# Block rows of a mixture of experts transposed by VectorE in 32x32 squares instead of by TensorE

## The diff under test

The rows are loaded as four DMAs, one for each quadrant of 32 partitions, in pieces of 64 columns (256 bytes), so that partition 32p+k holds, of each row 32j+k, the columns 64p to 64p+63. One VectorE transposition of 128x512 in 32x32 squares then gives the columns on partitions and rows along the free axis. The contraction index lies in another order over partitions (64p+32c+i instead of 128c+p), and W1 is loaded in that same order, in two DMAs. The token number and gates come in a DMA of their own. The high and low parts are computed from the transposed tile in SBUF instead of PSUM. TensorE has no transpositions of rows left; its matmuls read the rows in runs of 32 columns.

```diff
@@ -910,6 +910,8 @@
     NI = -(-NT // U)
     NTH = T // EB
     HM = FC // 2
+    NJ = EB // DT
+    NP = P // DT
     with ExitStack() as ctx:
         def sb(name, shape, dt):
             return ctx.enter_context(nc.sbuf_tensor(name, shape, dt))
@@ -936,12 +938,15 @@
         tab = sb("tables", [1, 2, NT], I32)
         prow = sb("idle_at", [1, E], I32)
         prf = sb("idle_at_f", [1, E], F32)
-        xb = sb("block_rows", [P, 2, ET, ROW], F32)
+        xb = sb("block_rows", [P, 2, NJ, KC, DT], F32)
+        xm = sb("block_marks", [P, 2, ET, ROW - D], F32)
+        xT = sb("block_T", [P, NJ, KC, DT], F32)
+        pad_t = sb("idle_rows", [P, ET, ROW], F32)
         tk = sb("block_tokens", [P, U, ET], I32)
         gt = sb("block_gates", [P, U, ET], F32)
-        pad = xb[:, 1]
-        xh = sb("block_T_hi", [P, 2, KC, EB], F32R)
-        xl = sb("block_T_lo", [P, 2, KC, EB], F32R)
+        pad = pad_t[:]
+        xh = sb("block_T_hi", [P, 2, NJ, KC, DT], F32R)
+        xl = sb("block_T_lo", [P, 2, NJ, KC, DT], F32R)
         sa = sb("silu_a", [P, FC, EB], F32)
         ac = sb("act", [P, FC, EB], F32)
         ah = sb("act_hi", [P, 2, FC, EB], F32R)
@@ -984,9 +989,9 @@
 
             return i * (U * per) + (u * per + (per if done is None else done))
 
-        def n2(i, u):
-
-            return i * (U // 2 * 16) + (u // 2 + 1) * 16
+        def n2(i, u, parts):
+
+            return i * (U // 2 * 16 * parts) + (u // 2 + 1) * 16 * parts
 
         def idle_rows(eng, experts):
 
@@ -1002,7 +1007,12 @@
                 if real(i, u - 2):
                     sp.wait_ge(s_xT, n(i, u - 2))
                     sp.wait_ge(s_meta, n(i, u - 2))
-                sp.dma_start(xb[:, u % 2], xs[bass.ds(r, EB), :].rearrange("(t p) c -> p t c", p=P)).then_inc(s_ld[u % 2], 16)
+                rows = xs[bass.ds(r, EB), :]
+                for p in range(NP):
+                    sp.dma_start(xb[p * DT:(p + 1) * DT, u % 2].rearrange("k j c i -> k j (c i)"),
+                                 rows[:, p * KC * DT:(p + 1) * KC * DT].rearrange("(j k) m -> k j m", k=DT)
+                                 ).then_inc(s_ld[u % 2], 16)
+                sp.dma_start(xm[:, u % 2], rows[:, D:ROW].rearrange("(t p) c -> p t c", p=P)).then_inc(s_ld[u % 2], 16)
 
             def load_w1(i, u):
 
@@ -1010,8 +1020,9 @@
                 if real(i, u - 2):
                     sp.wait_ge(s_w1h, n(i, u - 2, KC))
                     sp.wait_ge(s_w1l, n(i, u - 2, KC))
-                sp.dma_start(w1r[:, u % 2], w1.rearrange("e k n -> (e k) n")[bass.ds(e * D, D), :]
-                             .rearrange("(c p) n -> p c n", p=P)).then_inc(s_w1[u % 2], 16)
+                w = w1.rearrange("e k n -> (e k) n")[bass.ds(e * D, D), :].rearrange("(p c i) n -> c p i n", c=KC, i=DT)
+                for c in range(KC):
+                    sp.dma_start(w1r[:, u % 2, c, :], w[c]).then_inc(s_w1[u % 2], 16)
 
             def first():
                 sp.dma_start(bsp[:], b2.rearrange("e n -> (e n)").rearrange("(p n) -> p n", p=P)).then_inc(s_bl, 16)
@@ -1048,29 +1059,17 @@
                 mm(bank[0][:, 0:E], ones_bf[:], cm[:, GB, :], start=True, stop=True).then_inc(s_cnt, 1)
                 pe.wait_ge(s_b1l, 16)
                 nc.tensor.transpose(bank[5][:, 0:E * 2 * FC], b1r[:], ident[0:E * 2 * FC, 0:E * 2 * FC]).then_inc(s_b1t, 1)
-                to_T(0, 0)
-
-            def to_T(i, u):
-
-                pe.wait_ge(s_ld[u % 2], n2(i, u))
-                if real(i, u - 1):
-                    pe.wait_ge(s_xl, n(i, u - 1))
-                for c in range(KC):
-                    for t in range(ET):
-                        last = nc.tensor.transpose(bank[4][:, c * EB + t * P:c * EB + (t + 1) * P],
-                                                   xb[:, u % 2, t, c * P:(c + 1) * P], ident)
-                last.then_inc(s_xT, 1)
 
             def up(i, u, bk, half, side):
 
                 k = u % 2
                 for m in range(HM):
                     at = side * F + (HM * half + m) * P
-                    dst = bk[:, m * EB:(m + 1) * EB]
+                    dst = bk[:, m * EB:(m + 1) * EB].rearrange("p (j k) -> p j k", k=DT)
                     for c in range(KC):
-                        mm(dst, w1h[:, k, c, at:at + P], xh[:, k, c, :], start=(c == 0), stop=False)
-                        mm(dst, w1h[:, k, c, at:at + P], xl[:, k, c, :], start=False, stop=False)
-                        last = mm(dst, w1l[:, k, c, at:at + P], xh[:, k, c, :], start=False, stop=(c == KC - 1))
+                        mm(dst, w1h[:, k, c, at:at + P], xh[:, k, :, c, :], start=(c == 0), stop=False)
+                        mm(dst, w1h[:, k, c, at:at + P], xl[:, k, :, c, :], start=False, stop=False)
+                        last = mm(dst, w1l[:, k, c, at:at + P], xh[:, k, :, c, :], start=False, stop=(c == KC - 1))
                 return last
 
             def down(i, u, e):
@@ -1101,8 +1100,6 @@
                     if real(i, u - 1):
                         pe.wait_ge(s_ac, n(i, u - 1, FC, HM * (half + 1)))
                     up(i, u, bank[2 * half + 1], half, 1).then_inc(s_g, 1)
-                    if half == 0 and real(i, u + 1):
-                        to_T(i, u + 1)
                 if real(i, u - 1):
                     if isinstance(i, int) and blk(i, u) == 1:
                         pe.wait_ge(s_w2l, E)
@@ -1127,7 +1124,7 @@
                 x_hi(0, 0)
 
             def w1_hi(i, u):
-                act.wait_ge(s_w1[u % 2], n2(i, u))
+                act.wait_ge(s_w1[u % 2], n2(i, u, KC))
                 if real(i, u - 2):
                     act.wait_ge(s_g, n(i, u - 2, 2))
                 for c in range(KC):
@@ -1137,7 +1134,8 @@
                 act.wait_ge(s_xT, n(i, u))
                 if real(i, u - 2):
                     act.wait_ge(s_g, n(i, u - 2, 2))
-                nc.scalar.activation(xh[:, u % 2].rearrange("p c n -> p (c n)"), bank[4][:, :], ACT.Copy).then_inc(s_xh, 1)
+                nc.scalar.activation(xh[:, u % 2].rearrange("p j c k -> p (j c k)"),
+                                     xT[:].rearrange("p j c k -> p (j c k)"), ACT.Copy).then_inc(s_xh, 1)
 
             def silu(i, u, half):
                 act.wait_ge(s_a, n(i, u, 2, half + 1))
@@ -1238,6 +1236,7 @@
                     V.tensor_tensor(w2l[:, sl], w2r[:, e, :], w2h[:, sl].bitcast(F32), ALU.subtract).then_inc(s_w2l, 1)
                 w1_lo(0, 0)
                 dve.wait_ge(s_b1, 1)
+                square(0, 0)
                 meta(0, 0)
                 x_lo(0, 0)
 
@@ -1249,20 +1248,29 @@
 
             def meta(i, u):
 
-                dve.wait_ge(s_ld[u % 2], n2(i, u))
                 if real(i, u - U):
                     dve.wait_ge(s_add, n(i, u - U, 16 * ET))
-                V.tensor_copy(tk[:, u % U, :], xb[:, u % 2, :, TOK].bitcast(I32))
+                V.tensor_copy(tk[:, u % U, :], xm[:, u % 2, :, TOK - D].bitcast(I32))
                 e = dve.value_load(tab[0:1, 0, bass.ds(blk(i, u), 1)], min_val=0, max_val=E - 1)
                 for t in range(ET):
-                    V.tensor_copy(gt[:, u % U, t:t + 1], xb[:, u % 2, t, bass.ds(e + GATE, 1)])
+                    V.tensor_copy(gt[:, u % U, t:t + 1], xm[:, u % 2, t, bass.ds(e + (GATE - D), 1)])
                 V.tensor_copy(b1c[:, u % 2, :], b1T[:, bass.ds(e * (2 * FC), 2 * FC)]).then_inc(s_meta, 1)
 
+            def square(i, u):
+
+                dve.wait_ge(s_ld[u % 2], n2(i, u, NP + 1))
+                if real(i, u - 1):
+                    dve.wait_ge(s_xl, n(i, u - 1))
+                V.transpose(xT[:].rearrange("p j c k -> p (j c k)"),
+                            xb[:, u % 2].rearrange("p j c i -> p (j c i)")).then_inc(s_xT, 1)
+
             def x_lo(i, u):
 
                 dve.wait_ge(s_xh, n(i, u))
-                V.tensor_tensor(xl[:, u % 2].rearrange("p c n -> p (c n)"), bank[4][:, :],
-                                xh[:, u % 2].rearrange("p c n -> p (c n)").bitcast(F32), ALU.subtract).then_inc(s_xl, 1)
+                if real(i, u - 2):
+                    dve.wait_ge(s_g, n(i, u - 2, 2))
+                V.tensor_tensor(xl[:, u % 2].rearrange("p j c k -> p (j c k)"), xT[:].rearrange("p j c k -> p (j c k)"),
+                                xh[:, u % 2].rearrange("p j c k -> p (j c k)").bitcast(F32), ALU.subtract).then_inc(s_xl, 1)
 
             def mult(i, u, half):
                 dve.wait_ge(s_g, n(i, u, 2, half + 1))
@@ -1292,6 +1300,7 @@
             def slot(i, u):
                 if real(i, u + 1):
                     w1_lo(i, u + 1)
+                    square(i, u + 1)
                 mult(i, u, 0)
                 if real(i, u + 1):
                     meta(i, u + 1)
```

## The computation

```python
x = x + xattn(layernorm(x), ctx)            # 64 x 128 tokens, 256 columns, 16 heads
xf = layernorm(x).reshape(-1, 256)          # 8192 tokens
topk_val, topk_idx = jax.lax.top_k(xf @ Wr + br, 2)      # 8 experts, 2 for each token
scores = jax.nn.softmax(topk_val, axis=-1)
h = jnp.einsum('nd,edh->enh', xf, W1) + b1[:, None, :]
a, g = jnp.split(h, 2, axis=-1)             # 512 columns each
out_e = jnp.einsum('enh,ehd->end', jax.nn.silu(a) * g, W2) + b2[:, None, :]
out = jnp.sum(jnp.take_along_axis(out_e.transpose(1, 0, 2), topk_idx[:, :, None], axis=1) * scores[:, :, None], axis=1)
return x + out.reshape(x.shape)
```

## The kernel as it stood

| | |
|---|---|
| time, median of 3 (lowest to highest) | 1324.64 us (1323.4 to 1324.67) |
| profiled execution: its own time, its span | 1322.57 us, 1320.8 us |
| busy: TensorE, VectorE, ScalarE, GpSimd | 90%, 78%, 57%, 47% of the span |
| DMA queue q1 (SyncE's): packets, MB, share of 16 engines | 77808, 134.45, 31.7% |
| DMA queue q10 (ScalarE's, rows of about 1 KB): packets, MB, share | 2448, 2.44, 0.6% |
| load of a block's rows: size, issue to landing | 272.0 KB, 3.3 us |
| indirect add to the output: issue to landing | 4.3 us |
| chain that ended last: TensorE, DMA | 41%, 7% |

### Its profile

The page is one execution under the profiler, slowest core; times in us unless marked ns, Lnnn a source line. Parts: engine busy times, 40 slices in busy tenths (PEclk is TensorE's granted clock), DMA queues, the critical chain, the costliest instruction groups (busy, mean ns, idle before and its releaser), DMA issues.

```text
span 1320.8 us, 38188 instructions
## 1 busy us (share of the span) xinstructions
PE 1182.5 (90%) x12680; PEld 1049.6 (79%) x12681; DVE 1030.3 (78%) x2933; ACT 755.7 (57%) x1497; POOL 625.8 (47%) x729
## 2 busy tenths in 40 slices
PE   5999999999999999850399999999999999999996
PEld 4677777777776777540399999999999999999986
DVE  5788888888888888844478888888888888888674
ACT  5676666666666665421455556555555555555542
POOL 5245666666666655543034443444434444342334
PEclk9999999999999999955699999999999999999998
DMA  5122223333232322214767667676676776766653
GB/s 170 35 89 84 92 87 96 101 100 96 94 101 92 97 69 69 73 64 159 244 167 186 162 177 175 166 187 163 178 183 162 183 168 171 185 162 164 159 148 37
DMA packets 106958, 174.78 MB, mean 132 GB/s; under 512 B 13600, under 2 KB 82400, under 8 KB 106848
## 3 DMA queue, kind: packets, MB, share of 16 engines
q1 hardware_dynamic: 77808, 134.45, 31.7%
q0 software_dynamic: 26592, 36.46, 16.4%
q10 hardware_dynamic: 2448, 2.44, 0.6%
HBM read 125.17 MB, written 47.60 MB: 131 GB/s over the span
## 4 chain that ended last, share of the span: by engine, by line
PE 41%; DMA 7%; issue 2%; POOL 1%; SPq 1%; DVE 0%; ACTq 0%; ACT 0%; POOLq 0%; DVEq 0%
PE bank L1071 8%; PE bank L1072 8%; PE bank L1073 8%; DMA out_rows<-y_gated,block_tokens 6%; PE bank L1086 4%; PE bank L1087 4%; PE bank L1088 4%; PE bank L1060 2%; DMA w_raw<-in_L_ffn_W 1%; PE bank L1089 1%; POOL out_rows L1319 1%; SPq L1020 0%; DMA routed_rows<-block_rows 0%; ACTq L994 0%; DVE act L1274 0%
## 5 line engine op out<-in xcount | busy, mean ns | idle before, releaser
L1319 POOL DMA_INDIRECT out_rows<-y_gated,block_tokens x142 | 267.3, 1882 | 433.4 <-DVE y_gated L1289 338.8
L1071 PE MATMUL bank<-block_T_hi,w_hi 128*128 128x256 f32 x1136 | 330.9, 291 | 8.7 <-DVE block_T_lo L1264 8.5
L1072 PE MATMUL bank<-block_T_lo,w_hi 128*128 128x256 f32 x1136 | 319.0, 281 | 0.0
L1073 PE MATMUL bank<-block_T_hi,w_lo 128*128 128x256 f32 x1136 | 319.0, 281 | 0.0
L1071 PEld LDWEIGHTS bank<-block_T_hi,w_hi 128*128 128x128 f32 x1136 | 216.3, 190 | 10.6 <-DVE block_T_lo L1264 7.4
L1072 PEld LDWEIGHTS bank<-block_T_lo,w_hi 128*128 128x128 f32 x1136 | 215.9, 190 | 0.0
L1073 PEld LDWEIGHTS bank<-block_T_hi,w_lo 128*128 128x128 f32 x1136 | 215.4, 190 | 0.0
L1157 ACT ACTIVATE act_hi<-act 128x512 fp32r<-128x512 f32 x142 | 89.8, 632 | 193.7 <-DVE act L1274 193.7
L491 ACT ACTIVATE probs_T<-bank 128x512 f32<-128x512 f32 x256 | 132.2, 603 | 85.7 <-PE bank L322 85.7
L1247 DVE TENSOR_TENSOR w_lo<-w_raw,w_hi 128x1024 fp32r<-128x1024 f32 x142 | 167.7, 1222 | 11.5 <-ACT w_hi L1134 11.2
L1274 DVE SCALAR_TENSOR_TENSOR act<-bank,block_b,silu_a 128x256 f32<-128x256 f32 x284 | 124.3, 479 | 67.0 <-PE bank L1073 59.3
(11 more groups left out here) (159 smaller groups left out, 2519.0 us busy)
## 6 DMA issues: line engine op xcount, KB each, us to landing
w_raw<-in_L_ffn_W SPq DMA_DIRECT2D x71, 1024.0 KB
block_rows<-routed_rows SPq DMA_DIRECT2D x71, 272.0 KB, 3.3
x_in<-in_x SPq DMA_DIRECT2D x64, 128.0 KB, 2.3
ctx_T<-in_ctx SPq DMA_DIRECT2D x16, 512.0 KB
x_res<-in_x SPq DMA_DIRECT2D x64, 128.0 KB, 2.3
out_rows<-x SPq DMA_DIRECT2D x64, 128.0 KB, 2.0
w_raw<-in_L_ffn_W SPq DMA_DIRECT2D x8, 512.0 KB, 7.4
out_rows<-y_gated,block_tokens POOLq DMA_INDIRECT x142, 4.3
```

Source lines behind the costliest of these rows:

```text
L1071: mm(dst, w1h[:, k, c, at:at + P], xh[:, k, c, :], start=(c == 0), stop=False)
L1072: mm(dst, w1h[:, k, c, at:at + P], xl[:, k, c, :], start=False, stop=False)
L1073: last = mm(dst, w1l[:, k, c, at:at + P], xh[:, k, c, :], start=False, stop=(c == KC - 1))
L1319: nc.gpsimd.indirect_dma_start(out=out[:, :], out_offset=bass.IndirectOffsetOnAxis(ap=tk[:, u % U, t:t + 1], axis=0), in_=yg[:, u % 2, t, ...
```

## Expected

TensorE was taken to bound the stage of the blocks: 1324.6 us, less 31 for its transpositions, plus 10 (8 for DMA engines, GpSimd's adds and VectorE stalls, 2 for a later first block), gave 1304 us, range 1292 to 1342.

## Timing with the edit

Change in run time: +21.4%.

| | before | after |
|---|---|---|
| time, median | 1324.9 us | 1608.65 us |
| ratio to before, 95% interval | | 1.214 [1.2118, 1.2162] |
| profiled execution: its own time, its span | 1322.57 us, 1320.8 us | 1610.75 us, 1608.9 us |
| first and last gating by VectorE (start) | 668.5 and 1309.1 us | 692.4 and 1597.4 us |

A forecast was written before the change was run, and what follows sets the result against it.

The forecast's parts named there:

- the term for the DMA engines: Stage of the blocks: smaller row packets raise the engines' share from 0.70 to about 0.9; 8 us allowed, including VectorE stalls.
- TensorE as the bound, and 0.44 us a block off it: Stage of the 71 blocks: TensorE, busy 548 of 550 us, loses four transpositions, 0.44 us a block, 31 us in all.
- VectorE's transposition, 0.71 us, fits: In each block, VectorE's added 128x512 transposition, about 0.71 us, fits into its 0.97 us wait for TensorE.
- Small packets, 1.5 us a block on each engine: Load of the rows: small packets at 25 to 35 ns each add 1.5 us a block to each DMA engine.
- 2 us for a later first block: Ahead of the stage of the blocks: the first block starts later, costing 2 us.
- The strongest way to the other side: Blocks: packets of 50 ns or more make DMA engines or adds set 9.6 us, 1350 us; any slowdown over 0.2% got 0.29.

## Review

### Why the prediction was wrong

The prediction said 1304 us (1292 to 1342), and the kernel took 1608.65 us.

**The main cause: W1 was loaded by 4 of the 16 DMA engines.** To match the new order of the contraction index, the change loads W1 in two DMAs whose outermost dimension in memory has size 4. Three runs show the effect: this edit alone, made in the kernel before, took 1567.76 us (before: 1324.15); the changed kernel with W1 loaded by four DMAs with 32 outermost took 1312.67 us; the changed kernel with the rows in 1 KB pieces but W1 left alone still took 1583.57 us. (In the first and the third the products are not those of the reference, so they give a time alone.) The number of engines is read from the trace in two ways. The small packets of the pages give 4 for each W1 load with 4 outermost, under one completion write for each engine. And of W1's packets of 4 KB no more than 4 were in flight at once for 95% of the time, a single one as fast as before (median 162 ns against 159), where the kernel before had up to 16 and more. So a block's W1 took 12.95 us from its first packet to its last instead of 4.7, and the blocks came every 12.9 us instead of every 9.15.

**The step that failed** was the term for the DMA engines. The prediction priced only the rows' packets, and let W1, with the same bytes in the same 4 KB rows, go on as before. It also read the engines' load as a mean over 16, from 0.70 to about 0.9. After the change the mean was 0.49 and a load was the bound all the same: of the 1296 KB that a block loads, W1 is 1024 KB, so with the rows spread evenly over 16, an assumption, four engines got 1024 + 68 = 1092 KB and the other twelve 204 KB together.

**TensorE as the bound, and 0.44 us a block off it.** True of the kernel before, and the transpositions did leave; but TensorE was then busy for only 433 of 550 us and its work made 1% of the chain that ended last. With W1 spread it was the bound again (550 of 550 us), and the period went from 9.15 to 8.90 us (640.6 and 623.3 us from the first gating to the last, over 70), 0.25 us less instead of 0.44. What is missing lies in the matmuls of the up-projection, which read the rows in runs of 32 columns: they start 122 ns apart instead of 117, about 0.24 us for 48 of them. Writing the rows' parts without gaps brought 120 ns and a period of 8.82 us; the rest is open.

**VectorE's transposition, 0.71 us, fits.** Right: it took 0.70 to 0.71 us, and with W1 spread VectorE was busy for 477 of 550 us and TensorE did not wait for it.

**Small packets, 1.5 us a block on each engine.** Mis-sized, threefold. From 700 to 1250 us a packet of 256 bytes took 19.5 ns and one of 64 bytes 10.7 ns on average, where 25 to 35 had been taken, and one of 1088 bytes in the kernel before 56.7 ns: spread evenly over 16 engines, 64 x 19.5 + 16 x 10.7 - 16 x 56.7 ns is 0.5 us a block on each. In time, once W1 was spread, the pieces of 256 bytes against pieces of 1 KB made 3.9 us (1312.67 against 1308.73 us), with the same period in the traces. The share of 0.9 that the prediction named did come once W1 was spread, but it was 0.90 with 1 KB pieces too, so it is not the pieces of 256 bytes that made it: a 4 KB packet of W1 then took 292 ns on average, against 194 in the kernel before.

**2 us for a later first block.** It was 23.9 us in the changed kernel, where the chain ahead of it has a load of W1 of 13.5 us against 7.2 in the kernel before, and a store of the filler rows of 13.2 us against 4.3, and 6.2 us with W1 spread (first gating at 674.7 us instead of 668.5).

**The strongest way to the other side** was that small packets take 50 ns and DMA engines or GpSimd's adds set a period of 9.6 us, 1350 us in all, which lay outside the prediction's own range. DMA engines did set the period, but by W1's spread over them and not by the rows' pieces, and at 12.9 us. Its packets of 50 ns did not show either: they took 19.5 and 10.7.

### What to carry to other kernels

When a DMA's access pattern is rearranged, look at the size of the outermost dimension on both sides before counting bytes and packets: an outermost 4 put 1 MB on four engines, and splitting the load the other way, into four DMAs with 32 outermost, gave the time back. A low mean share of the DMA engines does not clear a load that everything waits for; count the small completion packets to see how many engines took part. A change of layout that pays on one operand is paid for on every operand that shares the contraction index, so each of those loads needs its own term in the sum.

### What the runs showed of the hardware

- A 1 MB load in two DMAs with 4 outermost took 13.4 to 15.2 us to land beside the other loads of a block, at most 4 of its packets in flight for 95% of the time. Issues of the token numbers' small DMA on the same queue took up to 3.49 us (median 2.2, shortest 0.39), and 0.39 in the median once W1 was spread.
- The completion packets can be read off the page: changes of +3976 (W1's loads as four DMAs instead of two) and -568 small packets (two instead of the one before) are exactly those of 16 for a DMA with 32 or 128 outermost and 4 for one with 4.
- With W1 in four DMAs of 32 partitions the DMA engines' share was 0.90 at 177 GB/s, against 0.70 at 172 GB/s with one DMA of 128 partitions (0.90 as well with the rows in 1 KB pieces). A 4 KB packet took 292 ns on average, against 194. It cost no time that showed; why the packets take longer was not tried.
- In the slowed kernel TensorE, idle for up to 5.1 us ahead of a block's up-projection, had a mean granted clock of 0.89 (of its levels of 1.2 and 2.4 GHz). The lower level showed in the matmuls that follow the idle time, those of the up-projection: 326 ns on average against 291. The first ones of the down-projection's groups, later in the block, kept 292 ns (291 before). The first line is of the kernel before, the other two of the changed one:

```profile
L1071 PE MATMUL bank<-block_T_hi,w_hi 128*128 128x256 f32 x1136 | 330.9, 291 | 8.7 <-DVE block_T_lo L1264 8.5
```

```profile
L1070 PE MATMUL bank<-block_T_hi,w_hi 128*128 128x256 f32 x1136 | 369.9, 326 | 242.2 <-DVE block_T_lo L1272 242.2
...
L1085 PE MATMUL bank<-w_hi,act_hi 128*128 x568 | 165.8, 292 | 0.0
```
